# A token-mixing language tower on eight cores: the negated row mean moved to VectorE, the last output tile treated apart, and a new order of the work

## The edit

Four things are changed. GpSimd no longer makes the negated row mean of a token tile; VectorE does, as a 128 x 1 operation right behind the tile's join. For the last tile alone, VectorE instead of GpSimd adds the output bias to the residual row (128 x 1024), right behind the tile's statistics. The last tile's final operation and its store are each made in two halves of 512 columns. And TURNS is another string: the same items, in another order. Among other moves in it, the first fill stands ahead of the squares of the first lora and dense weights and the second fill behind them; the last of the angle doublings that ScalarE helps in (doubling 8) stands behind the token statistics of tile 4, and not ahead of them; tower A is a step further ahead of tower B near the end; the last ten items are the same except that end_h2 of tile 7 stands one dense part earlier.

```diff
--- before.py
+++ after.py
@@ -58,10 +58,10 @@
 
 
 
-TURNS = ("RRRLGRLRGLHLLGLLGLNGLHLHLRNOFGFNLNFFNNFfGfGHFffFffHFGfJGOJWOFGFFHAWFfFffOGFHWfAfWWWGWHWGGGAAOWGfJFGG"
-         "F..Gf.ffRAGA...GWJ.GARHRGA.WA...AGGWJRAG...GAGJRBG.W.G..GA.BB...BBAJA.BJA..BBA.BABB.ABAOAB.AAB.BBBAB"
-         ".A.BA.BBBABAB.ABABA.BAAB.A.BBAB.BABA.BAABA.BABA..BAA.BA..BBABBAB.A.BABABA.A.B.BAA.AA..BBBABBAB..BAAA"
-         "BBAB..AABAA..AB.A..AB..BB.BB..BB..B")
+TURNS = ("RGGLRHLRHLGRRGLLLGLLNGLLLGGROFGLGFFNHNFNNNWFGWfWHfffOFfAOGFJJFfFfFGGWfHfFfOFFFGAfWHGHGGffAGWAOJFWFfW"
+         ".GWf..GGfJAAHG.R..AGWAARGRW...HAGWA.JGGG.AJRW.BA.G.GG.AR...B.B..BBABA..J.BJ.ABB.ABB.ABAOBA.ABBA.BABB"
+         "AB..B.ABABABB.ABABA.BAA.AB.BA.BBBAB.ABABAB.AB.A.BA.A..AAB.BABBAB.B.ABAABA.B.AB.AAABB.AABA.BAB.A.ABBA"
+         "BA.BBAA..BA.BA.BA.AB..BB.BB..B.B..B")
 
 
 def streams():
@@ -391,9 +391,11 @@
             sp.dma_start(bias_row[:, :], ffn_bias.partition_broadcast(P)).then_inc(i_bias, 16)
             for item in end_items:
                 t = item[1]
-                sp.wait_ge(e_out, end_nth[t] + 1)
-                sp.dma_start(out[P * t:P * t + P, :], DZ[:, t, :]).then_inc(s_out, 16)
-            sp.wait_ge(s_out, 16 * TILES)
+                for h in range(2 if end_nth[t] == TILES - 1 else 1):
+                    q = slice(HV * h, HV * h + HV) if end_nth[t] == TILES - 1 else slice(0, VOCAB)
+                    sp.wait_ge(e_out, end_nth[t] + 1 + h)
+                    sp.dma_start(out[P * t:P * t + P, q], DZ[:, t, q]).then_inc(s_out, 16)
+            sp.wait_ge(s_out, 16 * TILES + 16)
 
 
         @block.gpsimd
@@ -443,8 +445,6 @@
                     t = item[1]
                     s, n, w = t // TPS, TOKS_NTH[t], len(TOKS_OF[t])
                     c = slice(t, t + w)
-                    joined(pool, t + w - 1)
-                    g.tensor_tensor(tnm[:, c], tsum[:, c], mmean[:, 0:w], ALU.mult).then_inc(t_st[s], 1)
                     pool.wait_ge(t_mv[s], (t + w - 1) % TPS + 1)
                     g.tensor_tensor(tve[:, c], tvar[:, c], teps[:, 0:w], ALU.add).then_inc(t_ve[s], 1)
                     pool.wait_ge(t_ve[s], n)
@@ -470,7 +470,8 @@
                         folded(pool)
                     pool.wait_ge(free[banks(item)[0]], NTH[item][0] + 1)
                     after(pool, e_out, n - 1)
-                    g.tensor_tensor(hb(n), G[:, t, :], bias_row[:, :], ALU.add).then_inc(e_hb, 1)
+                    if n < TILES - 1:
+                        g.tensor_tensor(hb(n), G[:, t, :], bias_row[:, :], ALU.add).then_inc(e_hb, 1)
                     pool.wait_ge(e_mv, n + 1)
                     g.tensor_tensor(eve[:, t:t + 1], evar[:, t:t + 1], eps_t[:, 0:1], ALU.add).then_inc(e_ve, 1)
                     pool.wait_ge(e_ve, n + 1)
@@ -926,6 +927,7 @@
                         V.scalar_tensor_tensor(out=G[:, t, :], in0=G[:, t, :], scalar=1.0, in1=landing(t, k), op0=ALU.mult,
                                                op1=ALU.add, accum_out=tsum[:, t:t + 1]).then_inc(s_join, 1)
                         dve.wait_ge(s_join, JOINS[t] + k)
+                    V.tensor_scalar(tnm[:, t:t + 1], tsum[:, t:t + 1], -1.0 / VOCAB, None, ALU.mult).then_inc(t_st[t // TPS], 1)
                 elif kind == "angle_start":
 
                     dve.wait_ge(i_par, 16)
@@ -1134,6 +1136,10 @@
                                            op0=ALU.mult, op1=ALU.add, accum_out=esum[:, t, 0:1]).then_inc(free[b0], 1)
                     dve.wait_ge(free[b0], nth[0] + 1)
                     V.tensor_scalar(eqm[:, t:t + 1], esum[:, t, 0:1], -1.0 / (VOCAB * ROOT), None, ALU.mult).then_inc(e_st, 1)
+                    if i == TILES - 1:
+                        dve.wait_ge(i_bias, 16)
+                        dve.wait_ge(e_hb, i)
+                        V.tensor_tensor(hb(i), G[:, t, :], bias_row[:, :], ALU.add).then_inc(e_hb, 1)
                     V.nop().then_inc(free[b1], 1)
                 elif kind == "end_out":
                     t, i = item[1], end_nth[item[1]]
@@ -1146,7 +1152,10 @@
                     V.nop().then_inc(free["F1"], 1)
                     dve.wait_ge(e_rs, i + 1)
                     dve.wait_ge(e_hb, i + 1)
-                    V.scalar_tensor_tensor(out=DZ[:, t, :], in0=DZ[:, t, :], scalar=ers[:, t:t + 1], in1=hb(i), op0=ALU.mult, op1=ALU.add).then_inc(e_out, 1)
+                    for h in range(2 if i == TILES - 1 else 1):
+                        q = slice(HV * h, HV * h + HV) if i == TILES - 1 else slice(0, VOCAB)
+                        V.scalar_tensor_tensor(out=DZ[:, t, q], in0=DZ[:, t, q], scalar=ers[:, t:t + 1], in1=hb(i)[:, q],
+                                               op0=ALU.mult, op1=ALU.add).then_inc(e_out, 1)
 
 
 def kernel(x, L0_tok_W, L0_tok_b, L0_attn_Win, L0_attn_bin, L0_attn_ln1_w, L0_attn_ln1_b, L0_attn_phz_re,
```

## The computation

```python
def reference(x, ...):
    h = tok(x, W, b)                      # b + four table rows per token (its own and the three before)
    h = h + attn(layernorm(h), ...)       # 1024 -> 128, four layers, 128 -> 1024
    h = h + ffn(layernorm(h), ...)        # 1024 x 1024 dense and 16 rank-16 updates, + bias
    return h

# attn: h = x Win^T + bin; four times
    y = silu(layernorm(h) * l1w + l1b)
    h = h + sconv(y) * scl                # a decaying complex filter along the sequence
    y = layernorm(h) * l2w + l2b
    h = h + silu(y w1^T + b1) w2^T + b2
# then layernorm(h) Wout^T + bout
```

## Baseline

| what | value |
|---|---|
| time, median of 3 runs | 301.64 us (301.39 to 301.98) |
| the profiled execution's own time | 301.85 us |
| its span, slowest core | 299.8 us (cores: 294.9 to 299.8) |
| mean granted TensorE clock of that core | 0.962 |
| PE busy (matmul) | 249.7 us, 83% |
| DVE busy | 233.4 us, 78% |
| ACT busy | 139.2 us, 46% |
| POOL busy | 126.2 us, 42% |
| chain of waits: PE / DVE / DMA / issue / ACT / POOL | 37 / 29 / 15 / 8 / 6 / 2% |
| POOL idle ahead of gathers (L439), and what ended most of it | 28.0 us, ACT's fills (L507) 14.4 us |
| a whole tile's store, issue to landing | 2.7 us |

### One profiled run, no edit

How to read it: one execution, slowest core, us unless ns; L and a number is a source line. 1 busy time by engine, 2 the same in 40 slices (tenths; PEclk the granted TensorE clock), 3 DMA queues, 4 the chain that set the end, 5 groups by cost and what they waited for, 6 DMA issues and landing times.

```text
span 299.8 us, 4303 instructions; the slowest of 8 cores (294.9 to 299.8 us)
## 1 busy us (share of the span) xinstructions
PE 249.7 (83%) x1462; PEld 148.1 (49%) x1462; DVE 233.4 (78%) x576; ACT 139.2 (46%) x213; POOL 126.2 (42%) x157
## 2 busy tenths in 40 slices
PE   3106778739999997799977999999999999899991
PEld 1002233635565553575656566746674667344440
DVE  2867789887978978966977688678577844998785
ACT  1459667762766966634153242423332332412430
POOL 5106264747367573413230403241224111785983
PEclk9999899766999999989999999999999999999998
DMA  6999997797869883300002000000000000022133
GB/s 135 297 315 310 272 236 203 210 280 195 197 147 229 186 164 59 130 2 0 1 2 70 1 2 0 0 2 0 2 0 1 2 0 0 0 105 107 71 142 140
DMA packets 7945, 31.59 MB, mean 105 GB/s; under 512 B 1138, under 2 KB 1266, under 8 KB 6900
## 3 DMA queue, kind: packets, MB, share of 16 engines
q0 software_dynamic: 4608, 16.78, 23.6%
q1 hardware_dynamic: 3316, 14.54, 14.6%
HBM read 27.12 MB, written 4.19 MB: 104 GB/s over the span
## 4 chain that ended last, share of the span: by engine, by line
PE 37%; DVE 29%; DMA 15%; issue 8%; ACT 6%; POOL 2%; SPq 1%; another core or an unknown queue 0%; DVEq 0%; ACTq 0%
DMA G<-table,idx_sb 10%; PE D L641 6%; PE D L643 6%; PE D L642 6%; DMA Wbuf<-ffn_wt 6%; DVE cwA L1121 3%; DVE G L1133 3%; DVE DZ L1143 3%; PE A L781 3%; PE F L641 2%; PE F L636 2%; PE F L642 2%; PE F L643 2%; DVE cwB L1103 2%; DVE G L923 2%
## 5 line engine op out<-in xcount | busy, mean ns | idle before, releaser
L642 PE MATMUL D<-Wbuf,DZ 128*128 128x512 f16 x128 | 48.5, 379 | 0.0
L643 PE MATMUL D<-Wbuf,DZ 128*128 128x512 f16 x128 | 48.5, 379 | 0.0
L641 PE MATMUL D<-Wbuf,DZ 128*128 128x512 f16 x128 | 48.5, 379 | 0.0
L439 POOL DMA_INDIRECT G<-table,idx_sb x16 | 25.5, 1591 | 28.0 <-ACT G L507 14.4
L458 POOL TENSOR_TENSOR vrB<-mvB,eps_t 128x4 f32<-128x4 f32 x9 | 1.8, 201 | 59.6 <-DVE mvB L1090 59.6
L473 POOL TENSOR_TENSOR la<-G,wof 128x1024 f32<-128x1024 f32 x8 | 19.2, 2395 | 8.0 <-DVE G L1133 7.3
L603 ACT ACTIVATE DZ<-D,tds 128x512 f32<-128x512 f32 x16 | 10.9, 682 | 24.6 <-PE D L643 23.7
L643 PEld LDWEIGHTS D<-Wbuf,DZ 128*128 128x128 f16 x128 | 12.5, 98 | 15.1
L626 ACT ACTIVATE fgB<-F,b1p,sm 128x512 f32<-128x512 f32 x16 | 12.0, 777 | 14.9 <-PE F L643 14.9
L642 PEld LDWEIGHTS D<-Wbuf,DZ 128*128 128x128 f16 x128 | 12.5, 98 | 12.9
L641 PEld LDWEIGHTS D<-Wbuf,DZ 128*128 128x128 f16 x128 | 12.6, 98 | 12.7
(11 more groups left out here) (294 smaller groups left out, 708.9 us busy)
## 6 DMA issues: line engine op xcount, KB each, us to landing
Wbuf<-ffn_wt SPq DMA_DIRECT2D x4, 1024.0 KB, 20.7
out<-DZ SPq DMA_DIRECT2D x8, 512.0 KB, 2.7
DZ<-lora_bt SPq DMA_DIRECT2D x1, 1024.0 KB, 7.5
DZ<-lora_a SPq DMA_DIRECT2D x1, 1024.0 KB, 10.7
fgB<-w1t SPq DMA_DIRECT2D x1, 1024.0 KB
w<-w2t SPq DMA_DIRECT2D x1, 1024.0 KB, 4.8
dwx<-win_t SPq DMA_DIRECT2D x1, 512.0 KB, 29.6
wofc<-woutt SPq DMA_DIRECT2D x1, 512.0 KB, 31.8
```

What stands on the lines that cost most here:

```text
L439: g.indirect_dma_start(place, None, tables[q], bass.IndirectOffsetOnAxis(ap=idx_sb[:, t, q:q + 1].bitcast(u32), axis=0), compute_op=ALU.ad ...
L641: mm(dst, wh, ah, start=start, stop=False)
L642: mm(dst, wh, al, start=False, stop=False)
L643: return mm(dst, wl, ah, start=False, stop=stop)
```

## On the chip

Run time went up by 0.9%.

The changed kernel took 303.73 us (median of 6 runs, 302.91 to 305.22) where the kernel before took 301.51 us (median of 6, 300.37 to 301.98): 0.7% between the medians; over all the runs the ratio is 1.009, with a 95% interval of 1.0055 to 1.0126. It is slower by about 0.9%, and 300.4 us with 0.58 for faster was forecast. The experiments ran on two other chips: on the first one die had a lower clock in nearly every run of every kernel, that of before included (308.01 us), so its runs are compared with one another and on the four cores of the other die, and on the second, where the kernel before took 306.26 us, two of the eight runs of the new order alone are left out because one die was slowed.

A forecast was written before the change was run, and what follows sets the result against it. Gathers set the pace up to 115 us, then TensorE, nearly full until the tail. Order -1.5, negated mean -0.2 and tail +0.4 sum to -1.3 us from 301.6: 300.4 us predicted, range 298.6 to 302.6.

The forecast's parts named there:

- The step that failed: Behind 115 us TensorE is nearly full until the tail, so an order gains only what idle time of TensorE it removes.
- The front: Up to the gathers' last join: doubling moved behind tile 4's statistics, 1.5 us gained on TensorE; negated mean on VectorE, 0.2 us.
- The tail: Last tiles: bias add on VectorE +1.24 us, undisturbed scaling of tile 6 -0.47, split last store -0.4; together +0.4 us.
- The strongest way to the other side: Start: second fill and earlier gathers delay weight loads, TensorE's work begins 2 us later; 303.0 us; slower by over 0.2%: 0.26.

## Looking back

### Why the prediction was wrong

- **The main cause.** The new order of the two towers' steps behind about 190 us makes TensorE wait: from VectorE's first conv product of tower A's third layer, near 190 us, to the end it stands still for 7.5 us on every core where it had stood still for 3.1. That stretch grew by 3.7 us on five cores and by 4.8 on three. The new order alone, with none of the other changes, made the kernel slower by a ratio of 1.0097 (interval 1.0063 to 1.013), as much as the measured 1.009. With the mean, the bias add and the split store in, but the old order, the kernel took 306.41 us where the kernel before took 308.01 on the same chip, so these cost nothing in sum. In that same kernel, the new order put in behind about 175 us alone cost 3.7 us.

- **How the order does it.** TensorE's longest new wait is 2.4 us, near 197 us. Before, VectorE took tower B's statistics there, then tower A's, and then normalised both; GpSimd's rstd (the reciprocal standard deviation, 0.20 + 1.01 us) was ready each time. In the new order tower B is normalised first, and tower A's statistics follow. VectorE then waits 0.67 us for each rstd, and tower A's normalisation runs into GpSimd's multiply for tower B and takes 1.75 us, not 0.69. The sum, 2.40 us, is the 2.41 us that TensorE stood still ahead of tower A's transpose near 197 us. With these two items exchanged, and nothing else, the kernel before went from 306.26 to 307.68 us (ratio 1.0051, interval 1.0011 to 1.0091). Three more waits for a normalisation, of 0.7, 1.4 and 1.5 us, stand ahead of later transposes. None was undone by itself, so their causes are read from the traces: at the last one VectorE's normalisation takes 2.80 us beside GpSimd's bias add of 2.40, and at the one of 1.4 tower B's statistics stand between tower A's statistics and its normalisation. The cause of the one of 0.7 stays open.

- **What the clock adds.** Behind the wait of 2.4 us the granted clock fell to half, 1.2 GHz, on three of the eight cores, and these took 1.1 us longer from that conv product to the end (110.9 to 111.1 us against 109.8 to 110.0). The slowest core sets the time, and in the profiled execution it was one of these three. By the rule in the Trainium skill, TensorE: Matmul & The Clock Gate, section "What's actually happening", the clock is gated by how busy the array has lately been, and idling brings it down to 1.2 GHz; the trace agrees in direction, with a standstill of 2.41 us ahead of each such fall and a 512-column matmul of 0.63 us behind it where 0.38 is usual.

- **The step that failed.** The prediction said that behind 115 us TensorE is nearly full, and that an order gains only what idle time of TensorE it takes away. That is half of it: where an engine is full, an order has little to gain there and can still lose. I read the last ten items of the two orders and the front, and took what lies between, where letters of A and B had changed places many times, as neutral. It is worth +3.2 us on a core whose clock holds (109.8 to 110.0 us from that conv product to the end, less the 106.6 to 106.8 of the kernel with the old order there), and 1.1 more on one whose clock falls, and the sum had no term for it. The terms that it had came out better: with all of the change but the new order behind 175 us, the kernel took 306.05 us where the kernel before took 308.01 on that chip, and 296.4 against 297.8 on the cores of its faster die, where -1.3 was forecast.

- **The front, forecast at -1.7 us.** The mechanism was partly right. The last doubling's copies did leave the path ahead of tile 4's statistics, but I missed that a weight split of four operations (2.45 us) moved into their place. I counted 3 us off the path to the last join of the gathered rows; in the two traces it ended 1.4 us earlier (115.9 against 117.3 us, medians of 8 cores that spread by some 4 us), and TensorE's idle time between 95 and 135 us fell by 2.8 us (5.7 to 2.9), where I had counted 1.5. The conv product near 190 us began 2.4 us earlier (188.6 against 191.0 us); on one and the same chip the new front against the old one was worth 0.4 us (306.05 against 306.41), with runs that overlap. So about 0.4 to 2.4 us, not settled further.

- **The tail, forecast at +0.4 us.** It was about right. From the conv product near 190 us to the end the kernel with the moved operations and the old order took 106.8 to 106.9 us, against 106.1 to 106.3 before: +0.6. From the last tile's first end operation to the end of VectorE's last one, the changed kernel takes 8.5 us and not 7.5; in it the bias add is +1.23 us and the undisturbed scaling of tile 6 is -0.47. The store behind it takes 2.5 to 2.7 us and not 3.1, so the halves give back 0.3 to 0.6. The account of the last ten items missed that the ends of tile 6 and tile 5 also moved one dense part earlier, not only that of tile 7; this has no run of its own.

- **The strongest way to the other side** was put in the wrong place. I named the fills and the weight loads at the start and 303.0 us. That the time came near it is luck, for the kernel with the new front and the old back was not slower than the one with the old order throughout (306.05 against 306.41 us).

### What to carry to other kernels

When a change carries a new order, compare the two orders item by item over the whole kernel, and above all in the stretch where the limiting engine is full: that is where an order has little to gain and can lose. For each product of a helper engine, look at what the waiting engine does in the meantime: interleaving two streams one step deep (statistics of both, then normalisation of both) hid a latency near 197 us that the same operations in turn didn't hide. It isn't a rule: where the full engine needs one stream first, the other stream's statistics in between delay it, as in the wait of 1.4 us here. And cut two traces at an event that both orders share: the stretch up to the cut spread by 5 us between cores here, and the one behind it by 0.2 to 0.3 among cores with the same clock, which made a loss of 1% plain in one trace.

### What the runs showed of the hardware

- VectorE's and GpSimd's tensor-tensor operations on 128 x 512 f32 didn't run side by side here: the one that began later was stretched by about the other's remaining time. VectorE's took 1.75 us and not 0.69 when it began 0.06 us behind GpSimd's, which took its 1.26; and GpSimd's took 1.75 when it began 0.07 us behind VectorE's, which took its 0.69. The Trainium skill, GPSIMD Engine Reference, section "Key points", says that GpSimd shares its SBUF interfaces with VectorE, with contention for VectorE's instructions of two SBUF inputs; both operations here have two, and the traces agree.
- A standstill of TensorE of 2.41 us was followed by a stretch at half clock on 9 of the 24 cores of the three kernels that have it (3, 5 and 1 of 8), and at that place on none of the 40 cores of the five kernels without it, one of which waits 1.6 us there. What decides between the cores isn't settled.
